# Adaptive-norm block with recurrent mixer and attention: filling the query and key stacks from SBUF instead of through DRAM

## Chip, cores and metric

The kernel runs on one core of a Trainium2 chip. The metric is the device time of one execution in microseconds.

## The reference, cut to what matters

The input has 8 batches of 512 tokens with 128 channels. Two layers follow one another; each is a modulated layer norm with a mixer, then a modulated layer norm with a feed-forward part. The mixer of layer 0 is a gated recurrence, that of layer 1 is causal attention with 16 heads of 8 channels. The change touches the attention alone:

```python
q = split_heads(x @ Wq.T)
k = split_heads(x @ Wk.T)
v = split_heads(x @ Wv.T)
sim = jnp.einsum('bhid,bhjd->bhij', q, k) / math.sqrt(hd)
sim = jnp.where(causal_mask, neg, sim)
sim_max = jnp.max(sim, axis=-1, keepdims=True)
exp_sim = jnp.exp(sim - sim_max)
denom = jnp.sum(exp_sim, axis=-1, keepdims=True) + jnp.exp(denom_bias)
out = jnp.einsum('bhij,bhjd->bhid', exp_sim / denom, v)
```

## The kernel before, in words

All engines follow one timetable written out by hand. A batch passes through slots T = 0 to 199; 40 slots (PERIOD) make an iteration, and five batches are in flight, one iteration apart (DEPTH). In each slot each engine takes its steps for the five batches in a fixed order (`iterations`, line 272), so an engine that waits holds back all that stands behind it. Iterations at both ends are written out, those in the middle run as a loop of two.

Scores are computed with bf16 operands. Q and K (128 channels x 512 tokens, qk_full) are each split into three bf16 parts (qk_part): part 1 by ScalarE (line 622), the remainder by GpSimd (L466), part 2 by ScalarE (L626), part 3 by GpSimd (L472). A score is a product over 6 pairs of parts, 8 channels each; so a stack for one half of the heads has 48 rows, in which the six slots hold the parts needed. Even heads take rows 0 to 47, odd heads rows 48 to 95, and rows 96 to 101 carry the row maxima (q_stack) against -1 (k_stack, the ones rows, loaded once at L335). q_stack is 128 x 8 x 512 for a batch, and k_stack has 16 x 512 columns, those of the other half being zero; both are kept twice, for even and odd batches.

Filling the stacks moves data across partitions, which only a DMA does. SyncE (SPq in the views) issues all of them; `load` (L297) is the one line under which they stand, L298. For batch b in slots of T: at T_STORE_Q (85) it waits for the three parts of Q and stores them to DRAM (1 transfer); at T_STACK_Q (87) it waits until that has landed and loads the six slots of both halves (6 transfers to 24, 16 and 8 rows of each half); at T_STORE_K (88) it stores the parts of K (3 transfers); at T_STACK_K (92) it waits for these and loads k_stack (2 transfers of 48 rows). Between them stand, for the other batches, x_in (slot 0), the row-maximum loads of a group of heads (slots 1, 11, 21 and 31 of an iteration, 4 transfers each, L410) and the gate row gb1 (slot 5).

TensorE starts the scores of a batch at T_ROW (98), slot 18 of the iteration: `row_unit` (L744) computes scores for the row maxima, which VectorE reduces; 20 slots later `col_unit` (L773) computes them again, transposed, with the maximum subtracted, for ScalarE's exponential. At slot 18 TensorE waits first for stacks_loaded (L835) of the new batch, then, as the first column unit of the third group of the batch before, for max_loaded (L777), which the row-maximum loads of slot 11 raise.

Of the kernel before, what the change touches and what calls it, by code (L numbers as in the profile page):

```python
# [8 lines left out]
F32 = mybir.dt.float32  # L9
BF16 = mybir.dt.bfloat16  # L10

NB = 8
L = 512
# [18 lines left out]
RMS_EPS = 1e-8  # L32
LOADS = 2 * (PARTS + 1)

# [38 lines left out]
T_REST_Q = 81  # L73
T_REST_K = 83
T_PART2_Q = 83
T_PART2_K = 85
T_PART3_Q = 84
T_PART3_K = 86
T_V = 90
T_STORE_Q = 85  # L80
T_STACK_Q = 87
T_STORE_K = 88
T_STACK_K = 92
T_GATE1 = 104
# [22 lines left out]
def build(nc, x, w_in, w_norm, b_in, w_x, b_x, w_dt, b_dt, w_out, b_out, f0, c0T, wmod0,  # L107
# [3 lines left out]
    with ctx:  # L111
# [7 lines left out]
        mod_dram = nc.dram_tensor("mod_rows", (NB, 6 * D), F32).ap()  # L119
        q_dram = nc.dram_tensor("q_parts", (2, PARTS, HD, H, L), BF16).ap()  # L120
        k_dram = nc.dram_tensor("k_parts", (2, NS, HD, H, L), BF16).ap()

# [74 lines left out]
        q_stack = sb("q_stack", [P, 2, H // 2, L], BF16)  # L197
        k_stack = sb("k_stack", [P, 2, H, L], BF16)
        neg_one = sb("neg_one", [PARTS, L], BF16)
# [33 lines left out]
        hc1_ps hc1_done q_ps q_full k_ps k_full v_ps v_done  # L233
        part1_done rest_done part2_done part3_done parts_stored stacks_loaded
        gbo_done xbo_done wog1_done wg1_done
# [23 lines left out]
        def tiles(t):  # L259
            return t.rearrange("p (t c) -> p t c", t=NT)  # L260

        def by_half(t, half):
            return t.rearrange("p (t s) l -> p s t l", s=2)[:, half]

# [31 lines left out]
        def _(sp):  # L296
# [36 lines left out]
            for q in range(2):  # L333
                for half in range(2):
                    load(by_half(k_stack[KA + PARTS * half:KA + PARTS * (half + 1), q], half),  # L335
                         neg_one[:, :].unsqueeze(1).broadcast_to([PARTS, H // 2, L]), "ones_loaded")
# [6 lines left out]
            def stage(b, q, T):  # L343
# [15 lines left out]
                if T == T_LOAD_GB:  # L359

                    row = mod_dram[bass.ds(b, 1), 5 * D:].rearrange("o n -> (o n)").partition_broadcast(P)
                    load(gb1[:, :], row, "gb1_loaded")
                for n, (store, stack) in enumerate(((T_STORE_Q, T_STACK_Q), (T_STORE_K, T_STACK_K))):
                    stores = 16 * (1 + PARTS) * b + 16 * (1, 1 + PARTS)[n]
                    if T == store:

                        for done in ("part1_done", "part2_done", "part3_done"):
                            sp.wait_ge(s[done], 2 * b + n + 1)
                            stand_alone(sp, b)
                    if T == store and n == 0:  # L370
                        load(q_dram[q].rearrange("j d h l -> (d h) j l"), qk_part[:, 0], "parts_stored")
                    elif T == store:
                        slot = 0
                        for part in range(PARTS):
                            m = PARTS - part
                            load(k_dram[q, slot:slot + m].rearrange("j d h l -> (d h) j l"),
                                 qk_part[:, 1, part].unsqueeze(1).broadcast_to([P, m, L]), "parts_stored")
                            slot += m
                    if T == stack:
                        sp.wait_ge(s["parts_stored"], stores)  # L380
                        stand_alone(sp, b)
                    if T == stack and n == 0:
                        sp.wait_ge(s["stacks_loaded"], 16 * LOADS * b)
                        stand_alone(sp, b)
                        sp.wait_ge(s["col_ready"], floor0(NU * NG * (b - 1)))
                        stand_alone(sp, b)
                        for half in range(2):
                            row = HALF * half
                            for m in range(PARTS, 0, -1):
                                load(q_stack[row:row + HD * m, q],  # L390
                                     q_dram[q, 0:m].rearrange("j d (t s) l -> s (j d) t l", s=2)[half],
                                     "stacks_loaded")
                                row += HD * m
                    elif T == stack:
                        for half in range(2):
                            load(by_half(k_stack[HALF * half:HALF * (half + 1), q], half),
                                 k_dram[q].rearrange("j d (t s) l -> s (j d) t l", s=2)[half],
                                 "stacks_loaded")
                g, k = group_at(T, T_MAX)
# [23 lines left out]
        def _(pool):  # L423
# [6 lines left out]
            for m in (ident, identb):  # L430
# [8 lines left out]
            nc.gpsimd.memset(neg_one[:, :], -1.0).then_inc(s["k_zero"], 1)  # L439
            nc.gpsimd.memset(k_stack[:, 1].rearrange("p h l -> p (h l)").bitcast(F32), 0.0)\  # L440
                .then_inc(s["k_zero"], 1)
# [266 lines left out]
        def _(pe):  # L708
# [35 lines left out]
            def row_unit(b, q, g, k):  # L744

                G = NG * b + g
                pe.wait_ge(s["row_read"], floor0(NU * G + k - 1))
                dst = row_bank[k % 2]

                def scores(c0, t, half, tile, start):  # L750
                    pe.matmul(dst[:, c0:c0 + P * (tile + 1)],  # L751
                              q_stack[0:KA, q, t, P * tile:P * (tile + 1)],
                              k_stack[0:KA, q, 2 * t + half, 0:P * (tile + 1)], start=start, stop=False,
                              skip_group_check=True)

                def mask(out, m):
                    return pe.matmul(out, identb[:, :], mask_row[:, 0:m, :], start=False, stop=True,  # L757
                                     skip_group_check=True)

                if k < 4:  # L760
                    scores(0, 2 * g + k // 2, k % 2, 3, True)
                    mm = mask(dst[:, 3 * P:], 1)
                elif k < 8:
                    scores(0, 2 * g + (k - 4) // 2, k % 2, 2, True)
                    scores(3 * P, 2 * g + (k - 4) // 2, k % 2, 0, False)
                    mm = mask(dst[:, 2 * P:], 2)
                else:
                    scores(0, 2 * g, k - 8, 1, True)
                    scores(2 * P, 2 * g + 1, k - 8, 1, False)
                    mm = mask(tiles(dst[:, :])[:, 1::2], 2)  # L770
                mm.then_inc(s["row_ready"], 1)

            def col_unit(b, q, g, k):  # L773
# [7 lines left out]
                def scores(c0, t, half, tile, start):  # L781
                    pe.matmul(dst[:, c0:c0 + L - P * tile],  # L782
                              k_stack[0:KB, q, 2 * t + half, P * tile:P * (tile + 1)],
                              q_stack[0:KB, q, t, P * tile:L], start=start, stop=False,
                              skip_group_check=True)
# [139 lines left out]
        def _(dve):  # L925
            nc.vector.memset(k_stack[:, 0].rearrange("p h l -> p (h l)").bitcast(F32), 0.0)\
                .then_inc(s["k_zero"], 1)
# [236 lines left out]
```

## Time and profile before

| | us |
|---|---|
| median of 3 runs | 632.85 (631.48 to 633.65) |
| the profiled execution, device time | 635.28 |
| its span on the engines | 633.5 |
| TensorE busy | 485.6 |
| VectorE busy | 394.6 |
| ScalarE busy | 307.6 |
| GpSimd busy | 243.4 |

The busy times are those of the profiled execution; TensorE's granted clock is 0.862 of full on average over its span. The engines overlap, so the busy times do not add up; what sets the end is read from the chain of waits.

### The profile page before, as it was taken

To read this page: it belongs to the slowest core of one execution; us is meant where nothing else is said; L and a number is where in the kernel's file an instruction comes from. 1 tells how busy PE (TensorE), PEld (TensorE's weight loads), DVE (VectorE), ACT (ScalarE), POOL (GpSimd) and SP (SyncE) were. 2 spreads that over 40 slices of the span, in tenths; PEclk is the share of its full clock that TensorE was granted. 3 is DMA by queue.
4 is the path that set the end of the run, shared out by engine and by line. 5 is a ranking of instruction groups with operands and counts; after the bars stand their busy time and mean duration, and the time that the engine had idled before them with its cause. 6 is when DMAs were issued, how large, how long until landed. Compare 5 with 4: busy or idle time off the path is not lost.

```text
span 633.5 us, 12258 instructions
## 1 busy us (share of the span) xinstructions
PE 485.6 (77%) x4073; PEld 295.3 (47%) x4073; DVE 394.6 (62%) x1002; ACT 307.6 (49%) x563; POOL 243.4 (38%) x377
## 2 busy tenths in 40 slices
PE   3134516687998799879978799889888995999943
PEld 1012213345554465456545455546565653566532
DVE  5542255765677678658838586858676863777331
ACT  0011310274557356645656367636764663566621
POOL 4343442561346155614534355434543340311111
PEclk9555565788999899899979899979998998899995
DMA  4200061025004300440026002610170017000000
GB/s 118 66 17 0 9 145 42 18 63 115 23 18 97 85 24 2 115 101 23 4 63 136 20 23 62 133 22 23 45 138 17 2 57 142 2 17 10 2 21 18
DMA packets 39227, 32.27 MB, mean 51 GB/s; under 512 B 5621, under 2 KB 37878, under 8 KB 39166
## 3 DMA queue, kind: packets, MB, share of 16 engines
q1 hardware_dynamic: 39166, 31.49, 21.5%
q8 instruction: 35, 0.57, 0.4%
q14 instruction: 26, 0.21, 0.1%
HBM read 19.43 MB, written 11.56 MB: 49 GB/s over the span
## 4 chain that ended last, share of the span: by engine, by line
PE 47%; DVE 18%; DMA 11%; issue 10%; SPq 6%; ACT 4%; POOL 3%; DVEq 0%; POOLq 0%; ACTq 0%
PE pv_bank L815 10%; DMA k_stack<-k_parts 8%; PE row_bank L751 7%; SPq L298 6%; PE col_bank L782 6%; PE end L718 4%; PE front L718 4%; DVE max_block L1039 3%; DVE stats L997 3%; DMA k_parts<-qk_part 2%; PE front L712 2%; PE row_bank L757 2%; PE col_bank L788 2%; DVE ffn_out L1015 2%; PE front L890 2%
## 5 line engine op out<-in xcount | busy, mean ns | idle before, releaser
L636 ACT ACTIVATE probs<-col_bank 128x512 f32<-128x512 f32 x320 | 186.8, 594 | 124.8 <-PE col_bank L788 119.8
L751 PE MATMUL row_bank<-k_stack,q_stack 96*128 96x384 bf16 (+3 forms) x512 | 130.4, 317 | 54.6 <-DMA k_stack<-k_parts 40.1
L1036 DVE TENSOR_REDUCE row_max<-row_bank 128x1 f32<-128x512 f32 x128 | 86.9, 687 | 117.0 <-PE row_bank L757 115.9
L782 PE MATMUL col_bank<-q_stack,k_stack 102*128 102x128 bf16 (+3 forms) x512 | 127.1, 309 | 10.1 <-ACT probs L636 10.0
L1039 DVE TENSOR_REDUCE max_block<-row_bank 128x4 f32<-128x512 f32 x128 | 86.9, 684 | 30.8 <-PE row_bank L757 30.6
L751 PEld LDWEIGHTS row_bank<-k_stack,q_stack 96*128 96x128 bf16 x512 | 43.4, 100 | 107.5 <-issue 29.8
L815 PE MATMUL pv_bank<-probs,v_aug 128*32 128x256 f32 (+2 forms) x1536 | 92.9, 380 | 0.0
L757 PE MATMUL row_bank<-mask_row,identb 128*128 128x256 bf16 (+1 forms) x320 | 83.9, 262 | 0.0
L788 PE MATMUL col_bank<-mask_col,identb 128*128 128x256 bf16 (+1 forms) x320 | 82.4, 258 | 0.0
L782 PEld LDWEIGHTS col_bank<-q_stack,k_stack 102*128 102x128 bf16 x512 | 49.3, 100 | 38.2 <-ACT probs L636 16.9
L815 PEld LDWEIGHTS pv_bank<-probs,v_aug 128*32 128x32 f32 x1536 | 46.3, 117 | 42.1 <-issue 26.4
L448 POOL TENSOR_SCALAR var_eps<-mean_var 128x4 f32<-128x4 f32 x32 | 13.5, 423 | 109.9 <-DVE mean_var L1003 109.9
L459 POOL TENSOR_TENSOR x_hat<-h_ch 128x512 f32<-128x512 f32 x16 | 16.6, 1035 | 79.0 <-ACT h_ch L604 79.0
L1042 DVE TENSOR_REDUCE row_max<-row_bank 128x2 f32<-128x512 f32 x64 | 42.8, 681 | 1.8 <-PE row_bank L757 1.8
L757 PEld LDWEIGHTS row_bank<-mask_row,identb 128*128 128x128 bf16 x320 | 32.4, 101 | 18.7 <-issue 8.8
L604 ACT ACTIVATE h_ch<-front,mod_col 128x512 f32<-128x512 f32 x16 | 12.5, 779 | 53.2 <-PE front L712 53.2
L452 POOL TENSOR_TENSOR rstd<-var_eps,neg_half 128x4 f32<-128x4 f32 x32 | 34.0, 1064 | 4.3 <-POOL var_eps L448 2.9
L1008 DVE TENSOR_SCALAR x_hat<-x,mean_var,rstd 128x128 f32<-128x128 f32 x96 | 30.0, 358 | 5.6 <-POOL rstd L452 5.6
L472 POOL TENSOR_TENSOR qk_part<-qk_full,qk_part 128x512 bf16<-128x512 f32 x16 | 20.6, 1285 | 31.9 <-ACT qk_part L626 31.9
L788 PEld LDWEIGHTS col_bank<-mask_col,identb 128*128 128x128 bf16 x320 | 32.1, 100 | 0.9
L484 POOL CAST max_wide<-row_max 128x16 bf16<-128x16 f32 x32 | 6.8, 213 | 62.7 <-DVE row_max L1049 62.0
L466 POOL TENSOR_TENSOR qk_full<-qk_full,qk_part 128x512 f32<-128x512 f32 x16 | 18.5, 1155 | 23.8 <-ACT qk_part L622 23.8
(152 smaller groups left out, 756.0 us busy)
## 6 DMA issues: line engine op xcount, KB each, us to landing
k_stack<-k_parts SPq DMA_DIRECT2D x16, 384.0 KB
q_parts<-qk_part SPq DMA_DIRECT2D x8, 384.0 KB, 2.6
q_stack<-q_parts SPq DMA_DIRECT2D x16, 192.0 KB
k_parts<-qk_part SPq DMA_DIRECT2D x8, 384.0 KB, 3.7
mod<-mod_rows SPq DMA_DIRECT2D x8, 320.0 KB, 3.3
x_in<-in_L_attn_x SPq DMA_DIRECT2D x8, 256.0 KB, 2.8
q_stack<-q_parts SPq DMA_DIRECT2D x16, 128.0 KB
k_parts<-qk_part SPq DMA_DIRECT2D x8, 256.0 KB, 4.6
```

Of the source, the lines that this page charges most:

```text
L298: sp.dma_start(dst, src).then_inc(s[name], 16)
L452: nc.gpsimd.tensor_tensor(rstd[n][:, :], var_eps[n][:, :], neg_half[:, :], ALU.pow).then_inc(s[f"ln{n}_rs"], 1)
L636: nc.scalar.activation(probs[:, g % 2, k], col_bank[k % 2][:, :], ACT.Exp)\
L718: mm = pe.matmul(dst[:, P * t:P * (t + 1)], lhs[:, P * t:P * (t + 1)], rhs, start=True, stop=True)
L751: pe.matmul(dst[:, c0:c0 + P * (tile + 1)], q_stack[0:KA, q, t, P * tile:P * (tile + 1)], k_stack[0:KA, q, 2 * t + half, 0:P * (tile + 1)] ...
L757: return pe.matmul(out, identb[:, :], mask_row[:, 0:m, :], start=False, stop=True, skip_group_check=True)
L782: pe.matmul(dst[:, c0:c0 + L - P * tile], k_stack[0:KB, q, 2 * t + half, P * tile:P * (tile + 1)], q_stack[0:KB, q, t, P * tile:L], start= ...
L788: return pe.matmul(out, identb[:, :], mask_col[:, 0:m, :], start=False, stop=True, skip_group_check=True)
L815: mm = pe.matmul(pv_bank[32 * head:32 * (head + 1), lo:hi], v_aug[:, q, tile, HG * g + head, :], probs[:, g % 2, unit, at + lo:at + hi], s ...
L1036: nc.vector.tensor_reduce(dst[:, k, 3:4], src[:, :], AX_X, ALU.max)\
L1039: nc.vector.tensor_reduce(max_block[:, k - 4, :], tiles(src[:, :]), AX_X, ALU.max)\
L1042: nc.vector.tensor_reduce(dst[:, k - 8::2, 1], src[:, :].rearrange("p (n c) -> p n c", n=2), AX_X, ALU.max).then_inc(s["row_read"], 1)
```

## The change

Both DRAM tensors and the stores into them go. Each of the three parts is copied from SBUF into the slots of q_stack and k_stack that hold it, 8 rows at a time: 12 transfers of 64 KB for Q (from T = 82) and 12 for K (from T = 84), behind waits for part 1, then part 2, then part 3. The weights' rows are ordered so that partitions 0 to 63 of a part hold the even heads and 64 to 127 the odd ones, and k_stack is laid out by halves. ScalarE's and GpSimd's steps on the parts move one or two slots forward.

```diff
--- before.py
+++ after.py
@@ -30,7 +30,8 @@
 LOWEST = -3.0e38
 LN_EPS = 1e-5
 RMS_EPS = 1e-8
-LOADS = 2 * (PARTS + 1)
+SLOTS = (((0, 3, 5), (1, 4), (2,)), ((0, 1, 2), (3, 4), (5,)))
+LOADS = 2 * 2 * NS
 
 WEIGH = ((0, 0, 256), (0, 256, 512), (1, 128, 320), (1, 320, 512), (2, 256, 512), (3, 384, 512))
 BURSTS = {0: (0, 1, 2), 4: (3, 4, 5)}
@@ -71,16 +72,14 @@
 T_Q = 80
 T_K = 81
 T_REST_Q = 81
-T_REST_K = 83
-T_PART2_Q = 83
-T_PART2_K = 85
-T_PART3_Q = 84
-T_PART3_K = 86
+T_REST_K = 82
+T_PART2_Q = 82
+T_PART2_K = 83
+T_PART3_Q = 83
+T_PART3_K = 84
 T_V = 90
-T_STORE_Q = 85
-T_STACK_Q = 87
-T_STORE_K = 88
-T_STACK_K = 92
+T_STACK_Q = 82
+T_STACK_K = 84
 T_GATE1 = 104
 T_ROW = 98
 T_MAX = T_ROW + NU
@@ -117,8 +116,6 @@
 
 
         mod_dram = nc.dram_tensor("mod_rows", (NB, 6 * D), F32).ap()
-        q_dram = nc.dram_tensor("q_parts", (2, PARTS, HD, H, L), BF16).ap()
-        k_dram = nc.dram_tensor("k_parts", (2, NS, HD, H, L), BF16).ap()
 
 
         ident = sb("ident", [P, P])
@@ -195,7 +192,7 @@
         qk_full = sb("qk_full", [P, 2, L])
         qk_part = sb("qk_part", [P, 2, PARTS, L], BF16)
         q_stack = sb("q_stack", [P, 2, H // 2, L], BF16)
-        k_stack = sb("k_stack", [P, 2, H, L], BF16)
+        k_stack = sb("k_stack", [P, 2, 2, H // 2, L], BF16)
         neg_one = sb("neg_one", [PARTS, L], BF16)
         v_aug = sb("v_aug", [P, 2, NT, H, 32])
         row_max = sb("row_max", [P, 2, HG, NT])
@@ -231,7 +228,7 @@
         scan_step y_done out_ps x1_done
         hc0_ps hc0_done diff0_done mix0_done r0_ps r0_done k0_ps k0_done ksq0_done kv0_ps kv0_done x2_done
         hc1_ps hc1_done q_ps q_full k_ps k_full v_ps v_done
-        part1_done rest_done part2_done part3_done parts_stored stacks_loaded
+        part1_done rest_done part2_done part3_done stacks_loaded
         gbo_done xbo_done wog1_done wg1_done
         row_ready row_read max_fold max_step max_split max_ps max_copied max_loaded
         col_ready exp_done pv_done o_copied turn_ready denom_step o_norm
@@ -258,9 +255,6 @@
 
         def tiles(t):
             return t.rearrange("p (t c) -> p t c", t=NT)
-
-        def by_half(t, half):
-            return t.rearrange("p (t s) l -> p s t l", s=2)[:, half]
 
         def group_at(T, start):
 
@@ -332,7 +326,7 @@
             sp.wait_ge(s["k_zero"], 3)
             for q in range(2):
                 for half in range(2):
-                    load(by_half(k_stack[KA + PARTS * half:KA + PARTS * (half + 1), q], half),
+                    load(k_stack[KA + PARTS * half:KA + PARTS * (half + 1), q, half],
                          neg_one[:, :].unsqueeze(1).broadcast_to([PARTS, H // 2, L]), "ones_loaded")
 
             sp.wait_ge(s["modrow_done"], 1)
@@ -360,42 +354,23 @@
 
                     row = mod_dram[bass.ds(b, 1), 5 * D:].rearrange("o n -> (o n)").partition_broadcast(P)
                     load(gb1[:, :], row, "gb1_loaded")
-                for n, (store, stack) in enumerate(((T_STORE_Q, T_STACK_Q), (T_STORE_K, T_STACK_K))):
-                    stores = 16 * (1 + PARTS) * b + 16 * (1, 1 + PARTS)[n]
-                    if T == store:
-
-                        for done in ("part1_done", "part2_done", "part3_done"):
-                            sp.wait_ge(s[done], 2 * b + n + 1)
-                            stand_alone(sp, b)
-                    if T == store and n == 0:
-                        load(q_dram[q].rearrange("j d h l -> (d h) j l"), qk_part[:, 0], "parts_stored")
-                    elif T == store:
-                        slot = 0
-                        for part in range(PARTS):
-                            m = PARTS - part
-                            load(k_dram[q, slot:slot + m].rearrange("j d h l -> (d h) j l"),
-                                 qk_part[:, 1, part].unsqueeze(1).broadcast_to([P, m, L]), "parts_stored")
-                            slot += m
-                    if T == stack:
-                        sp.wait_ge(s["parts_stored"], stores)
-                        stand_alone(sp, b)
-                    if T == stack and n == 0:
+                for n, stack in enumerate((T_STACK_Q, T_STACK_K)):
+                    if T != stack:
+                        continue
+                    if n == 0:
                         sp.wait_ge(s["stacks_loaded"], 16 * LOADS * b)
                         stand_alone(sp, b)
                         sp.wait_ge(s["col_ready"], floor0(NU * NG * (b - 1)))
                         stand_alone(sp, b)
+                    for part, done in enumerate(("part1_done", "part2_done", "part3_done")):
+                        sp.wait_ge(s[done], 2 * b + n + 1)
+                        stand_alone(sp, b)
                         for half in range(2):
-                            row = HALF * half
-                            for m in range(PARTS, 0, -1):
-                                load(q_stack[row:row + HD * m, q],
-                                     q_dram[q, 0:m].rearrange("j d (t s) l -> s (j d) t l", s=2)[half],
-                                     "stacks_loaded")
-                                row += HD * m
-                    elif T == stack:
-                        for half in range(2):
-                            load(by_half(k_stack[HALF * half:HALF * (half + 1), q], half),
-                                 k_dram[q].rearrange("j d (t s) l -> s (j d) t l", s=2)[half],
-                                 "stacks_loaded")
+                            src = qk_part[P // 2 * half:P // 2 * (half + 1), n, part]
+                            for slot in SLOTS[n][part]:
+                                row = HALF * half + HD * slot
+                                dst = (q_stack[row:row + HD, q], k_stack[row:row + HD, q, half])[n]
+                                load(dst, src, "stacks_loaded")
                 g, k = group_at(T, T_MAX)
                 if k == 3:
 
@@ -437,7 +412,7 @@
             nc.gpsimd.memset(neg_half[:, :], -0.5).then_inc(s["pool_const"], 1)
             nc.gpsimd.memset(max_wide[:, :], 0.0).then_inc(s["pool_const"], 1)
             nc.gpsimd.memset(neg_one[:, :], -1.0).then_inc(s["k_zero"], 1)
-            nc.gpsimd.memset(k_stack[:, 1].rearrange("p h l -> p (h l)").bitcast(F32), 0.0)\
+            nc.gpsimd.memset(k_stack[:, 1].rearrange("p s t l -> p (s t l)").bitcast(F32), 0.0)\
                 .then_inc(s["k_zero"], 1)
             pool.wait_ge(s["pool_const"], 6)
 
@@ -750,7 +725,7 @@
                 def scores(c0, t, half, tile, start):
                     pe.matmul(dst[:, c0:c0 + P * (tile + 1)],
                               q_stack[0:KA, q, t, P * tile:P * (tile + 1)],
-                              k_stack[0:KA, q, 2 * t + half, 0:P * (tile + 1)], start=start, stop=False,
+                              k_stack[0:KA, q, half, t, 0:P * (tile + 1)], start=start, stop=False,
                               skip_group_check=True)
 
                 def mask(out, m):
@@ -780,7 +755,7 @@
 
                 def scores(c0, t, half, tile, start):
                     pe.matmul(dst[:, c0:c0 + L - P * tile],
-                              k_stack[0:KB, q, 2 * t + half, P * tile:P * (tile + 1)],
+                              k_stack[0:KB, q, half, t, P * tile:P * (tile + 1)],
                               q_stack[0:KB, q, t, P * tile:L], start=start, stop=False,
                               skip_group_check=True)
 
@@ -923,7 +898,7 @@
 
         @block.vector
         def _(dve):
-            nc.vector.memset(k_stack[:, 0].rearrange("p h l -> p (h l)").bitcast(F32), 0.0)\
+            nc.vector.memset(k_stack[:, 0].rearrange("p s t l -> p (s t l)").bitcast(F32), 0.0)\
                 .then_inc(s["k_zero"], 1)
             nc.vector.memset(y[:, :], 0.0).then_inc(s["vec_fill"], 1)
             nc.vector.memset(w_out_g[:, :], 0.0).then_inc(s["vec_fill"], 1)
@@ -1144,7 +1119,7 @@
     def give(name):
         a = _np.asarray(inputs[name])
         if name.endswith(("Wq", "Wk")):
-            a = a.reshape(H, HD, D).transpose(1, 0, 2).reshape(D, D)
+            a = a.reshape(H // 2, 2, HD, D).transpose(1, 2, 0, 3).reshape(D, D)
         if name.endswith(_TURNED):
             a = a.T
         a = _np.ascontiguousarray(a)
```

## Rows read from the trace of the kernel before

**Rows 1.** The page: span and the chain that ended last, shares by engine.

```profile
span 633.5 us, 12258 instructions
...
PE 47%; DVE 18%; DMA 11%; issue 10%; SPq 6%; ACT 4%; POOL 3%; DVEq 0%; POOLq 0%; ACTq 0%
```

**Rows 2.** TensorE's waits: total us, number, longest.

```profile
PE row_bank L751 <- DMA k_stack<-k_parts: 40.1, 8, 12.7
```

**Rows 3.** The chain that ended last, 310 to 360 us: start, us, what.

```profile
344.18 0.04 SPq L380
...
344.95 6.54 DMA k_stack<-k_parts
...
351.64 0.39 PE row_bank L751
```

**Rows 4.** Timeline of SyncE's queue, 312 to 356 us: start, us, issues.

```profile
326.24 3.02 SPq L298 DMA_DIRECT2D q_stack<-max_rows  x4
329.64 0.38 SPq L298 DMA_DIRECT2D q_parts<-qk_part  x1
330.25 0.36 SPq L298 DMA_DIRECT2D gb<-mod_rows  x1
332.60 4.38 SPq L298 DMA_DIRECT2D q_stack<-q_parts  x6
337.33 1.61 SPq L298 DMA_DIRECT2D k_parts<-qk_part  x3
341.10 3.03 SPq L298 DMA_DIRECT2D q_stack<-max_rows  x4
344.31 1.25 SPq L298 DMA_DIRECT2D k_stack<-k_parts  x2
```

**Rows 5.** Timeline of all engines, 314 to 356 us: the parts.

```profile
325.69 1.15 POOL L466 TENSOR_TENSOR qk_full<-qk_full,qk_part 128x512 f32<-128x512 f32 x1 [0.85 <-ACT qk_part L622]
...
327.81 1.16 POOL L472 TENSOR_TENSOR qk_part<-qk_full,qk_part 128x512 bf16<-128x512 f32 x1 [0.97 <-ACT qk_part L626]
...
332.01 0.63 ACT L626 ACTIVATE qk_part<-qk_full 128x512 bf16<-128x512 f32 x1
...
332.82 1.43 POOL L472 TENSOR_TENSOR qk_part<-qk_full,qk_part 128x512 bf16<-128x512 f32 x1 [3.85 <-ACT qk_part L626]
```

**Rows 6.** Timeline of TensorE, 344 to 353 us: around the wait.

```profile
347.26 0.60 PE L712 MATMUL turn<-ident,o_heads 128*128 128x128 f32 x4
...
351.93 0.38 PE L782 MATMUL col_bank<-q_stack,k_stack 102*128 102x512 bf16 x1
```

**Rows 7.** Timeline of all engines, 66 to 99 us: the first batch.

```profile
71.50 0.63 ACT L622 ACTIVATE qk_part<-qk_full 128x512 bf16<-128x512 f32 x1
```

**Rows 8.** Timelines of SyncE's queue: slot-1 issues, batches 1 and 7.

```profile
130.78 2.96 SPq L298 DMA_DIRECT2D q_stack<-max_rows  x4
...
514.68 2.95 SPq L298 DMA_DIRECT2D q_stack<-max_rows  x4
```

**Rows 9.** The chain: first batch's key loads, first scores of batches 1 and 7.

```profile
91.83 5.93 DMA k_stack<-k_parts
...
156.34 0.61 PE row_bank L751
...
537.73 0.61 PE row_bank L751
```

**Rows 10.** Stretches: length, busy us (and number) of each engine, clock, DMA share, GB/s.

```profile
17.50:18.50 1.00, 0.00 (x0) 0.00 (x0) 0.93 (x3) 0.00 (x0) 0.00 (x0) 0.71 0.15 24
...
335.00:336.00 1.00, 0.03 (x1) 0.04 (x2) 1.00 (x5) 0.51 (x1) 0.82 (x2) 1.00 1.00 172
336.00:337.00 1.00, 1.00 (x12) 0.52 (x16) 1.00 (x3) 0.27 (x1) 0.82 (x3) 1.00 0.74 76
```

**Rows 11.** Timeline of SyncE's queue, 9 to 23 us: the ones rows.

```profile
14.86 3.17 SPq L298 DMA_DIRECT2D k_stack<-neg_one  x4
```

**Rows 12.** Line 298, all transfers: from issue to landing.

```profile
DMA to landing us min/median/max: 1.7/3.5/5.5
```

## The prediction

> **What bounds the kernel now.** I read the page first [rows 1]: the profiled execution has a span of 633.5 us, and of the chain that ended last TensorE holds 47% and DMA 11%. So no single engine is the bound, and a transfer counts where TensorE stands still for it. The list of waits comes second [rows 2]: TensorE's longest wait is for the key stack, 40.1 us in 8 waits, one a batch. The first takes 12.7 us, so the other seven take 27.4 us, 3.9 us each.
>
> Third comes the chain of one batch of the loop, the one whose scores start at 351.6 us [rows 3]. Its two key loads are issued from 344.31 us [rows 4], land 6.5 us after the second issue, and the first score matmul starts at 351.64. The timeline of SyncE's queue [rows 4] shows why the loads are issued so late. The row-maximum loads of slot 1 are issued from 326.24 to 329.26. Then follow the query store, a wait until it has landed, six query loads (332.60 to 336.98), three key stores (to 338.94), the row-maximum loads of slot 11 (341.10 to 344.12), and only then the key loads. The parts themselves are early: the query parts are complete at 328.97 and the key's last part, as scheduled now, at 334.25 [rows 5]. TensorE has run out of earlier work at 347.86 [rows 6]. So the most that any faster filling can give in this batch is 351.64 - 347.86 = 3.8 us.
>
> **What the change removes.** In one batch it removes 12 issues, which held SyncE for 0.38 + 4.38 + 1.61 + 1.25 = 7.6 us [rows 4], and two landings that SyncE waited for. By size, 384 + 768 KB for the query and 768 + 768 KB for the key become 24 x 64 = 1,536 KB a batch.
>
> **What it adds.** It adds 24 issues, each of 8 destination rows of 8 KB. The nearest rows for an issue: six query loads in 4.38 us are 0.73 us each, four row-maximum loads in 3.02 us are 0.76, two key loads in 1.25 us are 0.63 [rows 4]. I take 0.73: those six loads have just this kind of destination, two of them with 8 rows. 24 x 0.73 = 17.5 us, with 15.1 and 18.2 as ends. Eight semaphore waits with their increments stand between them. One such pair takes about 0.13 us, from 344.18 to 344.31 [rows 3, 4]: 1.0 us.
>
> **The moved steps.** ScalarE's and GpSimd's work on the parts is the same in number and only moves earlier. The remainder of K is done at 326.84 [rows 5], so ScalarE's second part of K, now at 332.01, may start some 4 us earlier without waiting, and GpSimd's last part follows at about 330. I cost this at nothing; what hides it is SyncE, busy until 329.3 and then with the query's 12 transfers. If that cover is gone, one GpSimd step of 1.43 us is laid open. For the same reason the wait of each transfer for its own part brings nothing inside the loop. The other layout of k_stack and of the weights costs nothing on TensorE: each matmul reads the same 512 adjacent elements.
>
> **What stands behind SyncE's new work.** In its order come the gate row (0.36 us) and the row-maximum loads of slot 11 (3.02 us), now behind all 24. TensorE needs them for the first column unit of slot 18, right behind the first score unit. A small transfer lands at the earliest 1.7 us after its issue starts [rows 12], 1.0 us after the issue ends. Counted from the end of the slot-1 issues: 17.5 + 1.0 + 0.5 + 3.2 + 1.0 = 23.2 us until that column unit can start. Now it starts at 351.93 [rows 6], 22.7 us after 329.26.
>
> **The transfers themselves.** The sum above assumes that the DMA engines keep pace with the issue. The stretch table [rows 10] speaks on this. Query loads moved 172 GB/s from 335 to 336 us, but only 76 from 336 to 337, where the 8-row load of the first half is in flight; there 64 KB take 0.86 us. The ones rows are narrower, 3 rows and 24 KB a load: issued at 0.79 us each [rows 11], they flowed at 24 GB/s [rows 10]. That is 1.0 us a load for 8 KB a row, slower than they were issued. So a transfer to few rows is slower than its bytes suggest. Ends: 0.73 us (issue bound) and 1.0 us (8 rows as slow per row as 3). I take 0.86, the only row with 8 rows of destination.
>
> Then the last of the 24 is done 24 x 0.86 = 20.6 us after the first data. The first data came about 1.5 us after the issue started (issued from 332.60, data from about 334), and landing follows the last data by about 1.3 us. With 0.3 us for the row-maximum loads queued behind: 1.5 + 20.6 + 1.3 + 0.3 = 23.7 us.
>
> **The sum for the loop.** Now the first score matmul comes 22.6 us after the slot-1 issues end in batch 1 and 20.1 us in batch 7 [rows 8, 9]; over the seven batches it is 20.1 to 24.0, 21.8 on average. The change makes that 23.7: +1.9 us x 7 = +13 us.
>
> **The sum for the first batch.** Nothing stands ahead of SyncE there. Part 1 of Q is ready at 72.1 us [rows 7], the key stack lands at 97.76 [rows 9]. New: 72.1 + 1.5 + 20.6 + 1.3 = 95.5 us, a gain of 2.3 us. All parts are there by about 79 us, so none holds the row of transfers up.
>
> Together +13.3 - 2.3 = +11 us. The profiled execution took 635.3 us, 2.4 us more than the median of 632.85, so 646 on its own scale and about 643 us against the median. TensorE's longer stall may also lower its granted clock a little longer; its average over the span is 0.862 as it is, and I add nothing for that.
>
> **Rival 1: the issue is the bound, nothing changes.** If transfers to different rows overlap well, the 23.2 us hold, against 21.8 + 0.3 = 22.1 us for the same column unit now: +1.1 us x 7, less 4.5 us at the start (72.1 + 17.5 + 3.7 = 93.3, where 3.7 us is a landing between the 1.7 and the 5.5 of [rows 12]). That is +3, some 636 us on the median's scale. For it: the query's six loads together kept near their issue pace. Chance 0.30, half of it within 0.3%.
>
> **Rival 2: faster.** One mechanism: short issues. If an issue costs 0.63 us as for the key loads, 24 take 15.1 us, the column unit can start after 20.8 us, and the batch gains 1.3 us against 22.1; seven batches and 6.9 us at the start make -16, about 617 us. It decides from the point where an issue is under 0.68 us and a transfer under 0.78. Against it: the 8-row loads are among the 0.73. With milder forms of it, chance 0.25.
>
> **Rival 3: one transfer at a time, much slower.** If each transfer to 8 rows must end before the next one flows, and goes no faster per row than the ones rows, 24 x 1.0 = 24 us gives 27.1 us a batch: +5.3 x 7 + 1 = +38, 671 us, and more where the landing of one delays the next. For it: the flow of 24 GB/s on 3 rows. Against it: the next transfer goes to other rows here, which the ones loads did not. Chance 0.15. The Trainium skill's SBUF page (SBUF — State Buffer, Door 1: The DMA port swizzle) says that four adjacent partitions share one port of some 27 GB/s; the trace agrees with its 24 GB/s on 3 rows. By that rule 64 KB on 8 rows, two ports, take about 1.2 us, an estimate, and 24 of them one at a time would make some 710 us. What is left, 0.30, is my forecast itself with its own range of 637 to 660 us.
>
> **How the numbers follow.** About 0.3%, 2 us, is what a measurement of this kernel can tell from no change. Faster comes from rival 2, 0.25. No change takes half of rival 1, 0.15. Slower is the forecast, the rest of rival 1 and rival 3: 0.60. The range starts at 622 us, inside rival 2, and ends at 682, inside rival 3, and leaves out about 2 in 10.
>
> **What would show it.** In the profile of the changed kernel the key wait of TensorE must name q_stack or k_stack filled from qk_part. If the forecast holds, the wait is 5 to 7 us a batch in the loop, DMA flow during the 24 transfers is 70 to 80 GB/s, and the row-maximum loads of slot 11 are issued some 4 us later than now. With rival 1 the flow is 85 to 90 GB/s and TensorE's wait ends with the row-maximum loads. With rival 2 the 24 issues take under 16 us. With rival 3 the flow is at most 65 GB/s and the wait over 8 us. The forecast is wrong if the first scores of a batch come under 22 us after the slot-1 issues, or if another wait, of ScalarE or GpSimd for the moved parts, has grown.

## The result and the profile after

The changed kernel takes 653.85 us (median of 4 runs, 653.25 to 654.48) against 633.25 us before: slower, ratio 1.034, 95% interval 1.029 to 1.038. The forecast was 643 us with a range of 622 to 682. The direction came as forecast; the size, +20.6 us in place of +10, did not. Ratios are of fast runs alone, which leaves out one of experiment 5's four runs (619.70 us, over 1.5% above its fastest), and the trace read there is of that run.

The page of the changed kernel, to be read against [rows 1]: the span has grown by 18.5 us, SyncE's queue holds 21% of the chain that ended last, where it held 6%, and TensorE's share has gone from 47% to 37%. TensorE's own work has not grown (480.5 us busy in place of 485.6), and its mean granted clock is 0.857 where it was 0.862.

```profile
span 652.0 us, 12330 instructions
...
q1 hardware_dynamic: 30142, 22.05, 19.7%
...
PE 37%; SPq 21%; DVE 15%; issue 10%; DMA 9%; ACT 4%; POOL 3%; POOLq 0%; DVEq 0%; ACTq 0%
```

TensorE's waits after the change (total us, number, longest), the counterpart of [rows 2]:

```profile
PE row_bank L726 <- DMA k_stack<-qk_part: 64.7, 8, 13.8
```

It waited 40.1 us for the key stack and waits 64.7 now, in the same eight places. The growth of 24.6 us is more than the 18.5 us of the span, since TensorE comes to some of these waits earlier than before.

SyncE's queue in the same iteration as [rows 4], start and us of the issues:

```profile
328.77 3.04 SPq L292 DMA_DIRECT2D q_stack<-max_rows  x4
332.31 8.32 SPq L292 DMA_DIRECT2D q_stack<-qk_part  x12
340.83 7.99 SPq L292 DMA_DIRECT2D k_stack<-qk_part  x12
349.04 0.36 SPq L292 DMA_DIRECT2D gb<-mod_rows  x1
```

and the chain there, counterpart of [rows 3]:

```profile
348.21 5.95 DMA k_stack<-qk_part
354.31 0.61 PE row_bank L726
```

The 24 issues take 16.5 us (332.31 to 348.82); without a wait between them they start 0.66 us apart. SyncE is done early. But the last transfer lands only 6 us after its issue began. The data lag behind the issue, and the lag is what TensorE waits for. In the last batch it is larger; these rows are that batch's issues, of SyncE's timeline:

```profile
526.73 2.94 SPq L292 DMA_DIRECT2D q_stack<-max_rows  x4
529.78 7.93 SPq L292 DMA_DIRECT2D q_stack<-qk_part  x12
537.75 7.83 SPq L292 DMA_DIRECT2D k_stack<-qk_part  x12
```

and this is its first score, of TensorE's timeline, 26.6 us after the slot-1 issues end at 529.67 (the time in the bracket is TensorE's wait):

```profile
556.25 0.61 PE L726 MATMUL row_bank<-k_stack,q_stack 96*128 96x512 bf16 x1 [13.76 <-DMA k_stack<-qk_part]
```

From the end of the slot-1 issues to the first score it is 24.6 us in batch 1, 22.7, 22.7, 22.5 and 23.9 in the four batches of the loop (2 to 5), 26.5 and 26.6 in batches 6 and 7: 24.2 on average, where the same seven intervals of the kernel before gave 21.8 ([rows 8, 9] have the first and the last of them). 7 x 2.4 = 16.8 us. The first batch's first score comes at 99.00 in place of 97.81, +1.2:

```profile
99.00 0.61 PE L726 MATMUL row_bank<-k_stack,q_stack 96*128 96x512 bf16 x1 [13.51 <-DMA k_stack<-qk_part]
```

These 18 us are all but 0.5 us of the span's growth; what lies between the intervals stayed as it was (383.0 and 383.6 us in sum).

The stretch table (length, busy us of each engine, granted clock, DMA share, GB/s) over the transfers of the first batch, of one batch in the loop and of the last one:

```profile
76.00:88.00 12.00, 5.73 (x18) 4.13 (x18) 8.01 (x17) 3.95 (x7) 8.58 (x10) 0.64 0.57 65
338.00:350.00 12.00, 11.72 (x121) 7.96 (x121) 9.69 (x29) 6.88 (x13) 3.56 (x7) 1.00 0.58 83
536.00:548.00 12.00, 6.50 (x71) 4.48 (x69) 4.81 (x10) 5.36 (x11) 0.83 (x4) 0.98 0.59 67
```

64 KB at 65 to 83 GB/s are 1.01 to 0.79 us a transfer, all above the issue's 0.66. The DMA share is 0.57 to 0.59 of the 16 engines in all three.

### The profile page after: what moved, and what is told of

It reads as the page before. It is cut to its first block, busy times and chain, and to the rows that moved or that the text cites. A ratio compares the mean times of both kernels' runs of the same rounds, so it can differ in the third digit from the quotient of the medians.

```text
span 652.0 us, 12330 instructions
## 1 busy us (share of the span) xinstructions
PE 480.5 (74%) x4073; PEld 292.4 (45%) x4073; DVE 391.7 (60%) x1002; ACT 307.3 (47%) x563; POOL 239.8 (37%) x377
## 4 chain that ended last, share of the span: by engine, by line
PE 37%; SPq 21%; DVE 15%; issue 10%; DMA 9%; ACT 4%; POOL 3%; POOLq 0%; DVEq 0%; ACTq 0%
SPq L292 21%; PE pv_bank L790 8%; DMA k_stack<-qk_part 6%; PE row_bank L726 6%; PE col_bank L757 5%; PE front L693 3%; DMA q_stack<-max_rows 3%; DVE max_block L1014 3%; DVE stats L972 2%; PE end L693 2%; PE row_bank L732 2%; PE front L687 2%; DVE ffn_out L990 2%; PE col_bank L763 2%; PE front L869 2%
## 5 line engine op out<-in xcount | busy, mean ns | idle before, releaser
L726 PE MATMUL row_bank<-k_stack,q_stack 96*128 96x384 bf16 (+3 forms) x512 | 131.1, 318 | 78.7 <-DMA k_stack<-qk_part 64.7
L790 PE MATMUL pv_bank<-probs,v_aug 128*32 128x256 f32 (+2 forms) x1536 | 89.7, 370 | 0.0
L423 POOL TENSOR_SCALAR var_eps<-mean_var 128x4 f32<-128x4 f32 x32 | 10.0, 311 | 117.5 <-DVE mean_var L978 117.5
L441 POOL TENSOR_TENSOR qk_full<-qk_full,qk_part 128x512 f32<-128x512 f32 x16 | 18.5, 1155 | 26.1 <-ACT qk_part L597 26.1
L972 DVE BATCH_NORM_STATS2 stats<-x 128x6 f32<-128x128 f32 x96 | 22.4, 279 | 1.9 <-POOL x L523 1.7
```

Of the source, the lines that this page charges most:

```text
L726: pe.matmul(dst[:, c0:c0 + P * (tile + 1)], q_stack[0:KA, q, t, P * tile:P * (tile + 1)], k_stack[0:KA, q, half, t, 0:P * (tile + 1)], sta ...
L790: mm = pe.matmul(pv_bank[32 * head:32 * (head + 1), lo:hi], v_aug[:, q, tile, HG * g + head, :], probs[:, g % 2, unit, at + lo:at + hi], s ...
L972: nc.vector.bn_stats(stats[n][:, t], src[:, t]).then_inc(s[f"ln{n}_stat"], 1)
```

## The experiments

**Theory.** A transfer to 8 neighbouring rows is slow because of the rows that it writes to, few ways leading into so few of them; 24 such transfers need longer than their issue. **Rivals.** The 24 issues themselves; only 8 DMA engines taking part; reading from SBUF; the moved steps of ScalarE and GpSimd; the waits for single parts. A second question came with the kernel before: was the way through DRAM at fault at all, or its place in SyncE's queue?

**1. Transfers alone.** One kernel with eight series of 12 transfers and nothing else but a copy of x. `move` issues one transfer, `settle` waits until all have landed; `part` stands for a part of Q or K, `wide` for the stack. Three of the eight:

```diff
+def spread_rows():
+    for i in range(N):
+        h, r = i // 6, 8 * i
+        move(wide[r:r + 8, 0], part[64 * h:64 * (h + 1), :])
+    settle()
+def same_rows():
+    ...
+        move(wide[0:8, i], part[0:64, :])
+def rows16_small():
+    ...
+        move(wide[r:r + 16, i // 6, 0:4], part[0:64, :])
```

> This kernel leaves out everything but a copy of x; it only makes eight rows of 12 transfers each, one row after the other, each begun when the one before has landed: (1) SBUF to DRAM 64 KB; (2) the changed kernel's transfers, 64 KB to 8 different rows each, rows moving on; (3) the same, all to rows 0 to 7; (4) as 2 with the halves of the stack in turn; (5) 64 KB to 16 rows of 4 KB; (6) 128 KB to 16 rows of 8 KB; (7) as 2 but read from DRAM; (8) as 2 again. Theory (few destination rows are written slowly, four or so neighbours share one way in): 2 takes 0.8 to 1.0 us a transfer, 3 takes at least as long, about 1.4 us (16 KB... 64 KB on 8 rows at 24 GB/s for four rows), 5 about the issue time of 0.66, 6 about 1.3, 7 as 2. Rival (only 8 DMA engines take part, each at its own pace): 2, 3, 4 and 7 take the same, 5 and 6 half as much per byte as 2. Rival (reading SBUF is what is slow): 7 is clearly faster than 2 and 1 is as slow as 2.

The stretch table of this kernel, a stretch inside each of the eight series in their order (here the busy columns are VectorE and GpSimd; the last three are clock, DMA share and GB/s):

```profile
3.00:10.00 7.00, 0.00 (x0) 0.00 (x0) 1.00 0.43 103
12.00:22.00 10.00, 0.00 (x0) 0.00 (x0) 1.00 0.55 75
25.00:39.00 14.00, 0.00 (x0) 0.00 (x0) 1.00 0.54 56
42.00:53.00 11.00, 0.00 (x0) 0.00 (x0) 1.00 0.54 71
56.00:63.00 7.00, 0.00 (x0) 0.00 (x0) 1.00 0.30 103
65.00:77.00 12.00, 0.00 (x0) 0.00 (x0) 1.00 1.09 129
80.00:90.00 10.00, 0.00 (x0) 0.00 (x0) 1.00 0.48 73
93.00:103.00 10.00, 0.00 (x0) 0.00 (x0) 1.00 0.55 72
```

To DRAM (first) and to 16 rows (fifth) the same 64 KB flow at 103 GB/s, as fast as they are issued (12 in about 7.6 us). To 8 rows, a different 8 each time, they flow at 71 to 75 GB/s, 0.87 to 0.92 us each, in three lines of the table (second, fourth, eighth), and from DRAM (seventh) at 73, no faster: reading SBUF is not what is slow. Sent to the same 8 rows every time (third) they drop to 56 GB/s, 1.15 us each, with the same number of bytes, issues and engines. The rows written to matter. My figure for this series, 1.4 us, was too high. To 16 rows with 128 KB (sixth) the rate is 129 GB/s.

In the Trainium skill, the SBUF page (SBUF — State Buffer, Door 1: The DMA port swizzle) gives four neighbouring partitions one port of about 27 GB/s; 54 GB/s for 8 rows is an estimate from that. The 56 GB/s to the same rows agree with it. The 71 to 75 GB/s to changing rows lie above it and far below twice as much. The likely reason, which no run shows directly, is that a transfer to other rows begins while the last one still runs, and that this overlap is partial.

**2. Eight engines or eight rows.** Each transfer leaves marks of completion in the trace: 12 transfers to 8 rows leave 108, 9 each, against 192, 16 each, for 12 transfers to 16 rows. The Trainium skill (DMA: Bandwidth & Descriptors, Why a DMA increments its semaphore by 16 and not by 1) says that the count of engines is the largest number up to 16 that divides the slowest dimension of both sides, here 8, and that the issuing sequencer writes what is left of the 16 at once. One mark for that and 8 of engines make 9; the marks agree. So engines and rows had to be told apart:

```diff
+def rows64_8engines():
+    for i in range(N):
+        h = i % 2
+        move(wide[64 * h:64 * (h + 1), i, 0], dram[i, :, 0:8].rearrange("d t l -> d (t l)"))
+    settle()
```

> Again a kernel that only moves data and copies x; it leaves all computation out. Rows of transfers, each begun when the one before has landed: (1) fillers to DRAM; (2) the 24 transfers of one batch in the changed kernel's order, issued without a pause; (3) the same with three short instructions on SyncE ahead of each part; (4) with twelve; (5) 12 of 64 KB from DRAM to 64 rows, described as 8 rows of the source; (6) the same bytes to 64 rows, described as 64 rows of 1 KB; (7) as 2 again. Theory (the ways into 8 neighbouring rows set the pace): 5 runs at the issue's pace, about 0.65 us, although it may use 8 engines. Rival (8 engines): 5 takes 0.86 us or more, like the 8-row loads from DRAM, and 6 less. On the pace of 0.83 in the loop and 1.0 outside it: if pauses let the engines part from each other, 3 or 4 take less per transfer than 2 between first and last data; if pauses only delay, they take as long or longer.

Stretches inside the 24 transfers in the changed kernel's order, the 8-engine transfers to 64 rows, and the plain transfers to 64 rows:

```profile
24.00:40.00 16.00, 0.00 (x0) 0.00 (x0) 1.00 0.58 68
98.00:104.00 6.00, 0.00 (x0) 0.00 (x0) 1.00 0.38 107
108.00:113.00 5.00, 0.00 (x0) 0.00 (x0) 1.00 0.36 98
```

The second left 108 marks for its 12 transfers, so it ran on 8 engines too, and it kept up with its issue at 107 GB/s. It reads DRAM, as the seventh series of experiment 1 does; that one, with 8 engines and 8 rows, stood at 73. So 8 engines suffice for the pace of the issue; the 8 rows of the destination do not. The train of 24 alone took 0.93 and 0.94 us a transfer, between first and last data, in its two series without pauses. With pauses ahead of each part it took 0.91 and 0.96: pauses do not clearly speed the transfers up.

**3. Halves in turn.**

```diff
-                        for half in range(2):
-                            src = qk_part[P // 2 * half:P // 2 * (half + 1), n, part]
-                            for slot in SLOTS[n][part]:
+                        for slot in SLOTS[n][part]:
+                            for half in range(2):
+                                src = qk_part[P // 2 * half:P // 2 * (half + 1), n, part]
```

> The 24 transfers of the changed kernel in another order: for each slot the even heads' half, then the odd heads' half. Theory (each transfer crowds the ways in of its own 8 rows, and neighbours in the order that read and write other rows overlap better): 0.75 to 0.85 us a transfer also in the last batches, some 640 us. Rival (the pace is one engine's work for 8 KB, whatever the rows): no change, 654 us.

652.24 us, ratio to before 1.028 (1.020 to 1.036). No change beside the 653.85 of the changed kernel: this order of rows helps no more than the other. My expectation that more distant neighbours would overlap better fell. The rival named with it, the work of one engine, expects no change either and is not met here but in experiment 2.

**4. Fewer bytes, the same issues.** Each of the 24 transfers carries 256 tokens of 512; the kernel leaves out the true scores of the later tokens and computes with zeros there, which an added step writes into q_stack once at the start. The loads:

```diff
-                                load(dst, src, "stacks_loaded")
+                                load(dst[:, :, 0:L // 2], src[:, 0:L // 2], "stacks_loaded")
```

> The changed kernel with the same 24 transfers a batch, but each carries only the first 256 of the 512 tokens (32 KB); the other half of both stacks keeps zeros, written once at the start, so scores of later tokens are left out. Theory (8 rows take their data at some 70 GB/s): a transfer takes about 0.46 us, under the issue's 0.66, so the issue is the bound, the wait ends with the row-maximum loads some 21 us after the slot-1 issues, and the time is that of before or a little less, 620 to 634 us. If the 24 issues themselves were what makes the changed kernel slower, it stays at 650 us or more.

621.56 us, ratio 0.985 (0.979 to 0.992). Its waits of TensorE:

```profile
PE col_bank L759 <- DMA q_stack<-max_rows: 17.7, 7, 3.6
...
PE row_bank L728 <- DMA k_stack<-qk_part: 14.5, 7, 4.9
```

With the same 24 issues and half the bytes the kernel is 1.5% faster than before. So the issues are not what costs the changed kernel its time. The 24 transfers of the first batch now take 15.8 us from first to last data, 0.66 us each, the pace of their issue. What is left is what the forecast's first rival described: TensorE's wait now ends with the row-maximum loads behind the 24 issues, 17.7 us in 7 waits. The difference of some 32 us to the changed kernel is the price of the other half of the bytes at their slow pace.

**5. Sixteen rows for the query.** The two halves of a slot become neighbours in the stacks, so that Q takes 6 transfers of 128 KB to 16 rows.

```diff
-LOADS = 2 * 2 * NS
+LOADS = 3 * NS
...
+                            row = 2 * HD * slot
+                            if n == 0:
+                                load(q_stack[row:row + 2 * HD, q], qk_part[:, 0, part], "stacks_loaded")
+                                continue
```

> The stacks' rows are ordered so that the two halves of a slot are neighbours; a query part then goes to 16 rows in one transfer of 128 KB: 6 transfers for Q in place of 12, K as in the changed kernel. Both theories of the pace (few rows or few engines) give the 6 wide transfers about 0.9 us each and 18 transfers some 16 us in place of 21: the waits for the stacks shrink by 5 us and then end with the row-maximum loads or TensorE's own work, 4 us a batch gained against the changed kernel, 618 to 626 us. If the bytes alone set the pace, nothing changes: 654 us.

613.99 us (four runs, 610.13 to 619.70), ratio 0.966 (0.958 to 0.975): all the bytes of the changed kernel, 18 issues, half of the data to twice as many rows, and 40 us less. That is below the 618 to 626 expected. The wait for the stacks is down from 64.7 us:

```profile
PE row_bank L728 <- DMA k_stack<-qk_part: 31.1, 8, 8.6
```

This repairs the idea of the change, and it is 3% faster than the kernel before. It does not separate the fewer issues from the wider rows by itself; experiments 1 and 4 do.

**6. One wait for three parts.**

```diff
-                    for part, done in enumerate(("part1_done", "part2_done", "part3_done")):
+                    for done in ("part1_done", "part2_done", "part3_done"):
                         sp.wait_ge(s[done], 2 * b + n + 1)
                         stand_alone(sp, b)
+                    for part in range(PARTS):
```

> The changed kernel, but its 12 transfers of Q (and of K) wait once for all three parts. Theory (in the loop all parts are ready before SyncE comes to them; only in the first batch does the first part come early): the first batch's train starts 5 us later, nothing else changes: 656 to 660 us. Rival (the waits for single parts hold or help in every batch): some 5 us a batch more, or less time than 654.

661.25 us, ratio 1.040 (1.033 to 1.046). The first batch's issues start at 78.17 in place of 72.46, 5.7 us later, and the time grows by about 7, just over the 656 to 660 expected. TensorE's waits for the stacks grow by 5.9 us, from 64.7 to 70.6, and the first one alone by 5.8, from 13.5 to 19.3. So the separate waits of the change are worth what the first batch gains, and in the loop next to nothing.

**7. The moved steps alone**, put into the kernel before:

```diff
-T_REST_K = 83
-T_PART2_Q = 83
-T_PART2_K = 85
-T_PART3_Q = 84
-T_PART3_K = 86
+T_REST_K = 82
+T_PART2_Q = 82
+T_PART2_K = 83
+T_PART3_Q = 83
+T_PART3_K = 84
```

> The kernel before with nothing but the moved steps of ScalarE and GpSimd on the parts (slots 82 to 84 as in the change). Both theories: in the loop the loads still stand behind the query's landing and the row-maximum loads, so the time is that of before within 1%, some 3 us less at the start at most. If the moved steps cost the changed kernel something by themselves, it is slower than before by some us.

628.71 us, ratio 0.991 (0.987 to 0.995). They cost nothing; they gain about 5 us, and not where it was expected. The first batch's first score comes no earlier (98.17 in place of 97.81), and TensorE's wait is as long as before, 40.1 us there:

```profile
PE row_bank L751 <- DMA k_stack<-k_parts: 39.9, 8, 13.0
```

But the seven intervals from the slot-1 issues to the first score add up to 147.2 us in place of 152.7: the key loads end sooner, and TensorE comes to them sooner as well.

**8. The way through DRAM in another order.** The two stores first, then all loads, ahead of the row-maximum loads of slot 11; K's stores get a semaphore of their own, as they are now in flight while Q's landing is awaited. The parts stay at their slots.

```diff
-T_STORE_K = 88
-T_STACK_K = 92
+T_STORE_K = 86
+T_STACK_K = 88
...
-                    stores = 16 * (1 + PARTS) * b + 16 * (1, 1 + PARTS)[n]
+                    stored, stores = (("parts_stored", 16 * (b + 1)), ("k_stored", 16 * PARTS * (b + 1)))[n]
```

> The kernel before with the parts at their own slots (83 to 86), but both stores ahead of both loads and the key loads (slot 8) ahead of the row-maximum loads of slot 11. If the order on SyncE's queue is the gain of the early DRAM version, this one takes 590 to 600 us; if the earlier parts are needed as well, 610 to 625.

608.22 us, ratio 0.957 (0.951 to 0.964). It lies just below the range for earlier parts being needed as well and above that for the order alone. The order by itself gives most of the gain; TensorE's wait is less than half of the 40.1 us before:

```profile
PE row_bank L751 <- DMA k_stack<-k_parts: 19.2, 6, 11.2
```

**9. Both: early parts and early DRAM transfers.** As 8, with the parts as in 7 and these slots:

```diff
-T_STORE_Q = 85
-T_STACK_Q = 87
-T_STORE_K = 88
-T_STACK_K = 92
+T_STORE_Q = 82
+T_STACK_Q = 84
+T_STORE_K = 83
+T_STACK_K = 85
```

> The kernel before with the parts as early as in the change, both stores at slots 2 and 3, and both loads at slots 4 and 5, ahead of the row-maximum loads of slot 11; the stores of K have a semaphore of their own. If what counts in the kernel before is that the key loads stand behind two landings and the row-maximum loads, TensorE's wait for the key stack goes away in the loop: 3.8 us a batch and some 5 us at the start, 600 to 610 us. If the transfers through DRAM need all of that time, 630 us.

589.58 us, ratio 0.930 (0.923 to 0.937), the fastest kernel of the study, and some 10 us below the lower end of what was expected; where the rest comes from was not looked into. SyncE's queue in one iteration of it:

```profile
301.43 3.03 SPq L298 DMA_DIRECT2D q_stack<-max_rows  x4
304.83 0.39 SPq L298 DMA_DIRECT2D q_parts<-qk_part  x1
305.56 2.01 SPq L298 DMA_DIRECT2D k_parts<-qk_part  x3
308.03 4.37 SPq L298 DMA_DIRECT2D q_stack<-q_parts  x6
312.59 1.24 SPq L298 DMA_DIRECT2D k_stack<-k_parts  x2
314.06 0.41 SPq L298 DMA_DIRECT2D gb<-mod_rows  x1
315.78 3.06 SPq L298 DMA_DIRECT2D q_stack<-max_rows  x4
```

and its wait of TensorE:

```profile
PE row_bank L751 <- DMA k_stack<-k_parts: 11.0, 2, 8.7
```

All stores and loads are issued within 9 us (304.83 to 313.83) ahead of the slot-11 loads, where [rows 4] show them spread over 16. The key wait is gone but for two, 8.7 us of it in one. For this the kernel stores 1,152 KB a batch to DRAM and loads 1,536 KB back, traffic that the changed kernel was rid of.

## Why the prediction was right and wrong

**What bounds the kernel: right.** The time stood and fell with TensorE's wait for the key stack. The account by intervals, from the slot-1 issues to the first score plus the start of the first batch, adds up to 18 of the 18.5 us. The wait names k_stack filled from qk_part, as it had to; it is 4.4 to 5.8 us a batch in the loop, where 5 to 7 were forecast, but 8.0 to 13.8 in the others.

**Moved steps and waits for single parts: right, with one gain missed.** Experiment 7 shows the moved steps costing nothing. In the kernel before they even gain 5 us, which I had left at nothing; whether they gain it in the changed kernel, where the transfers set the end, no run shows. Experiment 6 has the single waits bringing little beyond the first batch.

**The issue: 0.73 us each, measured 0.66.** 16.5 us for the 24 with their waits in place of 18.5. It changed nothing, as the transfers set the end. The slot-11 loads are issued 17.9 us after the slot-1 issues, where it was 11.8: 6 us later. The prediction's own sum (17.5 + 1.0 + 0.5 = 19.0 us) made that 7; its last section put down 4, which did not follow from it.

**The transfers: the mechanism right, the term too small.** This is the step that failed: the 0.86 us put down for each of the 24 transfers. By the trace's data records a transfer took 0.83 to 0.89 us in the batches of the loop, as taken, but 0.94 in batch 1 and 0.99 to 1.01 in batches 0, 6 and 7; over all eight it was 0.92. Between first and last data that makes 11 us more than forecast. First data and landing took less than the 3.1 us allowed, 2.4 us, and gave some 4 back. So the interval came out at 24.2 us on average against 23.7 forecast: 0.5 x 7 = 3.5 us. The first batch, forecast to gain 2.3 us, lost 1.2: another 3.5 us. Together 7 of the missing 10 us. Of the rest, 2 are the difference between the profiled executions (18.5 us between the spans) and the medians (20.6), and 1 is rounding and the forecast's sum, which was +11. The row behind the 0.86 holds 8-row data mixed with wider loads. It was right for the loop; the ones rows, with their 1.0 us, were right for the batches at the ends. The prediction had both numbers and took one of them for all eight batches; nothing in the rows told which batch would follow which.

**The rivals.** Rival 1 (the issue is the bound) is what experiment 4 makes true by halving the bytes: 621.56 us, not 636. With 0.66 in place of 0.73 us an issue the rival's own sum gives some 623. Rival 2 (faster through short issues) had its issue almost right and failed on its other condition, a transfer under 0.78 us. Rival 3 (one transfer at a time) is half true: the end batches run at its 1.0 us a transfer, but even there a transfer takes less than the 1.15 us measured with all transfers to the same rows, so they seem to overlap still.

**What stays open.** Why the same train takes 0.83 to 0.89 us a transfer inside the loop and about 1.0 outside was not settled. Alone it takes 0.93. Pauses (experiment 2) and the order of the halves (experiment 3) do not make the difference. Another way to fill the stacks was not tried either. It is this kernel that leaves all moving across partitions to DMA here; TensorE can do it too, as the transposes that it runs for the attention output show (`turn<-ident,o_heads` in [rows 6]).

## What to carry to other kernels

The number of destination rows is a term of its own in a transfer: trains of 64 KB transfers to 8 changing rows went at 65 to 79 GB/s, to 16 rows or more at 103 to 107, as fast as they were issued. Before a detour through DRAM is taken out, look at what stands behind what on the issuing queue: putting the same DRAM transfers ahead of other loads gained 4%, early parts and slots another 3%, while the direct path lost 3%. Where a price comes from a stretch that mixes several kinds of transfers, measure the train by itself: the 24 transfers alone took 0.93 us each, and in the kernel 0.92 on average.

## What was not expected of the hardware

The DMA share of the stretch table does not tell how much is moved. It was 0.55 at 75 GB/s to changing groups of 8 rows, 0.54 at 56 GB/s to the same 8 rows, and 0.30 at 103 GB/s to 16 rows; the share adds up the time that packets take, and one of 1 KB took 117, 153 and 46 ns on average in the three. And 8 KB pieces read from DRAM (the seventh series of experiment 1) went no faster into 8 rows than 1 KB pieces from SBUF: 73 against 71 to 75 GB/s.
